# Four graph layers in one kernel: the degrees of the setup counted from sign matrices, and a fill left out of the first scatter

### Which function is being tuned?

```python
def segment_mean_parts(src, dst, n):
    # L0: mean over the edges that end at a node, with the node itself counted
    cnt0 = segment_sum(ones(E), dst, n) + 1.0
    # L1: messages are summed by src
    counts = maximum(segment_sum(ones(E), src, n), 1.0)
    # L3: mean over the edges that end at a node
    deg = maximum(segment_sum(ones(E), dst, n), 1.0)

x = layernorm(x + L0(x, edges, edge_weight))     # sums by dst, twice
x = layernorm(x + L1(x, edges))                  # sums by src
x = layernorm(x + L2(x, edge_attr, edges))       # sums of edge_attr by dst
x = layernorm(x + L3(edges, edge_type, x))       # sums by dst, twice
```

### Which lines change?

The degrees: `low_hit` is now written by ScalarE as the sign of (node - low + 0.5), which is +1 from the edge's low bits upward and -1 below. The product with `member` gives twice a running count less the group's total; `counts_of` halves it and takes differences of neighbours. The 392 counting products no longer stand in two loops of their own: `counted` puts two of them into each of the 49 batches of places of the first sort, one into each batch of the second sort's member sums, four into each of its batches of places, and the rest behind its step tables. `member` is 296 tiles long instead of 196, used as a ring, so that the second sort's rows can be made beside the first's. The inverse degrees by dst are made after the second sort's places. The record rows and the load of the sorted fields are issued by SP instead of ScalarE. GpSimd's `memset` of `pause` and its drain in each fourth batch are left out.

```diff
 CHUNKS = 7
+PARTS_AT = (0, 13, 25, 37, BATCHES)
+MEMBERS = TILES + K * PARTS_AT[2]
 NO_NODE = 60000.0
...
         low_f = {n: front(f"low_{n}", [P, TILES]) for n in ("dst", "src")}
-        member = front("member", [P, TILES, GROUPS], BF16)
-        pause = front("pause", [P, 100])
+        member = front("member", [P, MEMBERS, GROUPS], BF16)
         row = front("row", [P, ROW_RING, K, FIELDS + D], I32)
+        counts_at = front.at
         in_eight = front("in_eight", [P, 8, GROUPS])
+        counted_to, front.at = front.at, counts_at
+        count = front("count", [GROUPS, ROWS])
+        front.at = counted_to
         ahead = front("ahead", [P, 8, GROUPS])
...
         s_low = sem("s_low")
+        s_lowf = sem("s_lowf")
         s_counted = sem("s_counted")
...
 
+        def member_at(name, tile):
+
+            return (SORTS.index(name) * TILES + tile) % MEMBERS
+
+        def part_of(batch):
+
+            return max(c for c in range(4) if PARTS_AT[c] <= batch)
+
         def reload(engine, name):
...
                 sp.dma_start(tile[tuple(slice(None) for _ in tile.shape)], ap).then_inc(s_win, 16)
+            for b in range(BATCHES):
+                if b >= ROW_RING:
+                    sp.wait_ge(s_scat[b % 4], 64 * (b // 4 - 1))
+                if b == 0:
+                    sp.wait_ge(s_record, 1)
+                for part, ap in attr_parts(b):
+                    sp.dma_start(part, ap).then_inc(s_row[b % ROW_RING], 16)
+                sp.dma_start(row[:, b % ROW_RING, :, 0:FIELDS], record[:, b * K:b * K + K, :]).then_inc(s_row[b % ROW_RING], 16)
             sp.wait_ge(s_bpart, 1)
...
             sp.dma_start(rel_d.rearrange("(p r) d -> p r d", r=11), rel_in[:, :, :]).then_inc(s_relst, 16)
+            reload(sp, "dst")
 
...
             sp.wait_ge(s_relst, 16)
+            sp.wait_ge(s_sorted, 16)
             stage_end(sp)
...
                     held(s_place, b // 7 + 1)
-                if b % 4 == 3:
-                    pool.memset(pause[:, :], 0.0)
-                    pool.drain()
                 held(s_row[b % ROW_RING], rows_in(b))
...
                 dve.drain()
-                dve.tensor_copy(bin_f[:, :], part_i[:, :])
                 dve.tensor_copy(low_f[name][:, :], key_i[:, :])
+                dve.tensor_copy(bin_f[:, :], part_i[:, :])
                 dve.drain()
+                dve.tensor_scalar(low_f[name][:, :], low_f[name][:, :], -1.0, 0.5, ALU.mult, ALU.add).then_inc(s_lowf, 1)
                 for c in range(4):
-                    k = slice(c * BATCHES, (c + 1) * BATCHES)
-                    dve.tensor_tensor(member[:, k, :],
-                                      iota_t[:, 0:GROUPS].rearrange("p (a b) -> p a b", a=1).to_broadcast([P, BATCHES, GROUPS]),
-                                      bin_f[:, k].rearrange("p (k a) -> p k a", a=1).to_broadcast([P, BATCHES, GROUPS]), ALU.is_equal)\
+                    lo, n = K * PARTS_AT[c], K * (PARTS_AT[c + 1] - PARTS_AT[c])
+                    at = member_at(name, lo)
+                    if name == "src" and at < TILES:
+                        dve.wait_ge(s_degree, at + n)
+                    dve.tensor_tensor(member[:, at:at + n, :],
+                                      iota_t[:, 0:GROUPS].rearrange("p (a b) -> p a b", a=1).to_broadcast([P, n, GROUPS]),
+                                      bin_f[:, lo:lo + n].rearrange("p (k a) -> p k a", a=1).to_broadcast([P, n, GROUPS]), ALU.is_equal)\
                        .then_inc(s_member, 1)
...
                         tile = i * K + k
-                        last = dve.tensor_tensor_reduce(out=junk[:, j * K + k, :], in0=member[:, tile, :],
+                        last = dve.tensor_tensor_reduce(out=junk[:, j * K + k, :], in0=member[:, member_at(name, tile), :],
                                                         in1=ps[:, 4 + j % 2, k * GROUPS:(k + 1) * GROUPS], scale=1.0, scalar=0.0,
...
 
-            def lows(name):
+            def counts_of(name):
 
                 n = SORTS.index(name)
-
-                def some(i):
-
-                    for j in range(28):
-                        if not isinstance(i, int) or j >= 4:
-                            dve.wait_ge(s_degree, TILES * n + i * 28 + j - 3)
-                        dve.tensor_scalar(low_hit[:, j % 4, :], node_of[:, :], low_f[name][:, bass.ds(i * 28 + j, 1)], None, ALU.is_equal)\
-                           .then_inc(s_low, 1)
-
-                some(0)
-                with dve.Fori(1, TILES // 28) as i:
-                    some(i)
                 dve.wait_ge(s_counted, n + 1)
+                dve.tensor_scalar(remain[:, :], ps[0:GROUPS, 1 - n, :], 0.5, None, ALU.mult)
+                dve.drain()
+                upto = remain[:, :].rearrange("g (k p) -> g k p", k=K)
+                of = count[:, :].rearrange("g (k p) -> g k p", k=K)
+                dve.tensor_tensor(of[:, 1:K, :], upto[:, 1:K, :], upto[:, 0:K - 1, :], ALU.subtract)
+                dve.tensor_tensor(of[:, 0, 1:P], upto[:, 0, 1:P], upto[:, K - 1, 0:P - 1], ALU.subtract)
+                dve.tensor_tensor(of[:, 0, 0:1], upto[:, 0, 0:1], upto[:, K - 1, P - 1:P], ALU.add)
+                dve.drain()
 
...
 
-                dve.tensor_scalar(degree[:, :], ps[0:GROUPS, 1, :], plus, least, ALU.add, ALU.max)
+                dve.tensor_scalar(degree[:, :], count[:, :], plus, least, ALU.add, ALU.max)
                 dve.drain()
...
 
-            lows("dst")
-            in_parts("l0", 1.0, 1.0)
-            in_parts("l3", 0.0, 1.0)
             members("src", src_i)
             places("src")
+            counts_of("dst")
+            in_parts("l0", 1.0, 1.0)
+            in_parts("l3", 0.0, 1.0)
             step_tables("src")
-            lows("src")
+            counts_of("src")
             in_parts("l1", 0.0, 1.0)
-            dve.tensor_scalar(linked[:, :], ps[0:GROUPS, 1, :], 1.0, None, ALU.min).then_inc(s_parts, 1)
+            dve.tensor_scalar(linked[:, :], count[:, :], 1.0, None, ALU.min).then_inc(s_parts, 1)
             keys_of_tiles("dst")
...
             act.dma_start(rel_in[:, :, :], t["L3_gnn_rel_emb"].rearrange("(p r) d -> p r d", r=11)).then_inc(s_rel_in, 16)
-            for b in range(BATCHES):
-                if b >= ROW_RING:
-                    act.wait_ge(s_scat[b % 4], 64 * (b // 4 - 1))
-                if b == 0:
-                    act.wait_ge(s_record, 1)
-                for part, ap in attr_parts(b):
-                    act.dma_start(part, ap).then_inc(s_row[b % ROW_RING], 16)
-                act.dma_start(row[:, b % ROW_RING, :, 0:FIELDS], record[:, b * K:b * K + K, :]).then_inc(s_row[b % ROW_RING], 16)
-            act.wait_ge(s_cdve, 3)
-            reload(act, "dst")
-            act.wait_ge(s_sorted, 16)
+            act.wait_ge(s_const, 2)
+            for n, name in enumerate(SORTS):
+                act.wait_ge(s_lowf, n + 1)
+                for tile in range(TILES):
+                    i = TILES * n + tile
+                    if i >= 4:
+                        act.wait_ge(s_degree, i - 3)
+                    act.activation(low_hit[:, i % 4, :], node_of[:, :], ACT.Sign, bias=low_f[name][:, tile:tile + 1]).then_inc(s_low, 1)
             stage_end(act)
...
             def four_members(name, chunk):
-                return member[:, bass.ds(chunk * K, K), :].rearrange("p k b -> p (k b)")
+                at = member_at(name, chunk * K)
+                return member[:, at:at + K, :].rearrange("p k b -> p (k b)")
 
...
                 for i in range(BATCHES):
-                    pe.wait_ge(s_member, 4 * n + K * i // BATCHES + 1)
-                    if (K * i + K - 1) // BATCHES > K * i // BATCHES:
-                        pe.wait_ge(s_member, 4 * n + (K * i + K - 1) // BATCHES + 1)
+                    pe.wait_ge(s_member, 4 * n + part_of(i) + 1)
                     h = i % CHUNKS % 2
...
                                      stop=(i >= BATCHES - 2), skip_group_check=True)
-                last.then_inc(s_hist, 1)
+                    if i == BATCHES - 1:
+                        last.then_inc(s_hist, 1)
+                    counted(n)
                 pe.wait_ge(s_summed, n + 1)
...
                               skip_group_check=True).then_inc(s_moved, 1)
+                    counted(2 + 2 * n)
 
...
 
-            def counted(name):
-
-                n = SORTS.index(name)
-                if n:
-                    pe.wait_ge(s_parts, 2)
+            counting = {"upto": 0}
 
-                def some(i):
+            def counted(tiles):
 
-                    for j in range(28):
-                        pe.wait_ge(s_low, TILES * n + i * 28 + j + 1)
-                        pe.matmul(ps[0:GROUPS, 1, :], member[:, bass.ds(i * 28 + j, 1), :].rearrange("p a b -> p (a b)"),
-                                  low_hit[:, j % 4, :], start=(isinstance(i, int) and j == 0), stop=False, skip_group_check=True)\
-                            .then_inc(s_degree, 1)
-
-                some(0)
```

(37 more changed lines are left out.)

### What does the profiler show before the change?

The page is one execution under the profiler, slowest core; times in us unless marked ns, Lnnn a source line. Parts: engine busy times, 40 slices in busy tenths (PEclk is TensorE's granted clock), DMA queues, the critical chain, the costliest instruction groups (busy, mean ns, idle before and its releaser), DMA issues.

```text
span 4244.3 us, 81804 instructions
## 1 busy us (share of the span) xinstructions
PE 3584.1 (84%) x18554; PEld 2227.4 (52%) x18662; DVE 3352.7 (79%) x12759; ACT 2250.4 (53%) x5008; POOL 2938.5 (69%) x3125
## 2 busy tenths in 40 slices
PE   4674999999678999687999999996678775779997
PEld 1221444688234666333899999995234442234553
DVE  8986754466765787744899999998987998887998
ACT  0000367533146888543566666665146774256888
POOL 4765644577676999776566666664675997775887
PEclk7877999999899999899999999998899997999999
DMA  3334567888246888345455555552467884467886
GB/s 86 96 95 66 161 210 238 271 282 259 83 154 234 283 286 278 125 153 198 141 174 168 176 166 175 171 169 81 118 204 237 263 262 154 147 211 263 288 291 227
DMA packets 536151, 811.12 MB, mean 191 GB/s; under 512 B 129245, under 2 KB 184005, under 8 KB 535709
## 3 DMA queue, kind: packets, MB, share of 16 engines
q1 hardware_dynamic: 318844, 532.13, 39.6%
q10 hardware_dynamic: 162769, 169.41, 11.8%
q0 software_dynamic: 54096, 104.47, 8.9%
HBM read 493.49 MB, written 311.41 MB: 190 GB/s over the span
## 4 chain that ended last, share of the span: by engine, by line
PE 51%; DVE 18%; POOL 12%; issue 9%; DMA 5%; DVEq 2%; ACT 1%; POOLq 1%; ACTq 0%; SPq 0%
PE ps L1611 14%; POOL got L722 5%; PE ps L1776 4%; PE ps L1757 4%; PE ps L1758 4%; POOL records_by_dst L672 4%; DVE hit L1087 4%; PE ps L1736 2%; DVE stat L1276 2%; PE ps L1678 2%; PE ps L1677 2%; POOL rstd L757 2%; PE ps L1737 2%; PE ps L1767 2%; PE ps L1644 2%
## 5 line engine op out<-in xcount | busy, mean ns | idle before, releaser
L757 POOL TENSOR_TENSOR rstd<-vare,neg_half 128x4 f32<-128x4 f32 x490 | 550.3, 1123 | 265.7 <-DVE vare L1151 237.1
L1611 PE MATMUL ps<-hit,got 128*128 128x512 bf16 x1148 | 458.8, 400 | 246.4 <-DVE hit L1087 126.1
L1358 ACT ACTIVATE evac<-ps 128x512 f32<-128x512 f32 x392 | 234.1, 597 | 687.4 <-PE ps L1611 667.1
L1611 PE MATMUL ps<-hit,rest 128*128 128x512 bf16 x1148 | 459.4, 400 | 94.5 <-DVE hit L1087 92.1
L722 POOL DMA_INDIRECT got<-nodes_l,sorted_by_dst x392 | 394.4, 1006 | 165.8 <-issue 110.6
L1611 PE MATMUL ps<-hit,tail 128*128 128x512 bf16 x1148 | 457.0, 398 | 1.4 <-issue 0.2
L1611 PEld LDWEIGHTS ps<-hit,got 128*128 x1172 | 118.6, 101 | 588.2 <-issue 493.6
L1179 DVE TENSOR_TENSOR nT<-sums,ps 128x512 f32<-128x512 f32 x392 | 263.4, 672 | 177.6 <-PE ps L1656 121.9
L1343 ACT ACTIVATE ps<-zeros 128x512 f32<-128x512 f32 x588 | 344.3, 598 | 28.9 <-SPq L431 10.6
L722 POOL DMA_INDIRECT got_pair<-in_x,sorted_by_dst x196 | 197.8, 1009 | 199.5 <-PE ps L1611 127.8
L1380 ACT ACTIVATE aff<-ps,shift,rstd 128x128 f32<-128x128 f32 x784 | 290.7, 447 | 1.0 <-POOL shift L773 0.9
(11 more groups left out here) (282 smaller groups left out, 10342.1 us busy)
## 6 DMA issues: line engine op xcount, KB each, us to landing
nodes_l<-xout SPq DMA_DIRECT2D x196, 256.0 KB, 3.2
xin<-nodes_l SPq DMA_DIRECT2D x196, 256.0 KB, 3.5
sums<-sums_l SPq DMA_DIRECT2D x196, 256.0 KB, 2.9
sums_l0a<-evac_pair ACTq DMA_DIRECT2D x98, 256.0 KB
sums_l<-evac_pair ACTq DMA_DIRECT2D x98, 256.0 KB
sums<-sums_l0a SPq DMA_DIRECT2D x98, 256.0 KB
sums_l0b<-evac ACTq DMA_DIRECT2D x98, 256.0 KB
sums<-sums_l0b SPq DMA_DIRECT2D x98, 256.0 KB
```

The costliest lines, as they stand in the source:

```text
L757: pool.tensor_tensor(rstd[:, n, at, :], vare[:, n, at, :], neg_half[:, :], ALU.pow)\
L1358: act.activation(w.evac[h][:, slot, :], ps[:, BANKS * h + g % BANKS, :], ACT.Copy).then_inc(s["out"].sem, 1)
L1611: last = pe.matmul(into, part.rearrange("p a d -> p (a d)"), w.hit[:, i % w.hits, :], start=False, stop=False, skip_group_check=True)
```

### What were the times without the change?

| | us |
|---|---|
| median of three runs | 4245.79 |
| lowest and highest | 4240.31, 4248.95 |
| the profiled execution | 4246.29 |
| its span | 4244.3 |
| busy: PE, DVE, ACT, POOL | 3584.1, 3352.7, 2250.4, 2938.5 |

### Did it help?

Change in run time: -0.48%.

| us | before | after |
|---|---|---|
| median | 4242.21 (10 runs, 4239.51 to 4248.95) | 4223.7 (9 runs, 4214.39 to 4229.8) |
| span of the profiled execution | 4244.3 | 4216.9 |
| first comparison of the first edge window | 373.48 | 348.05 |
| from there to the end of the span | 3870.8 | 3868.9 |
| busy: DVE, ACT | 3352.7, 2250.4 | 3240.9, 2490.3 |

The ratio after to before is 0.9952, 95% interval 0.9942 to 0.9962: some 20 us faster, between 16 and 25. In the two profiled executions all but 2 us of the difference lie in the setup, which is 373.48 - 348.05 = 25.4 us shorter. The median shows less than these two single executions, inside a spread of 15 us among the runs after.

The account below looks back on a forecast made before the run. The prediction took the degrees' path, ending near 349 us behind the scatter's 343, to bound the setup. With the setup 20 us shorter than 369 us and later stages unchanged, it gave 4226 us, between 4213 and 4245.

Parts of the forecast that it names:

- the scatter sets the end of the setup: Before the first edge window, GpSimd's 196 record scatters run to 351.7 us and the sorted records' load ends at 368.8 us.
- the fills are worth 28 us: In GpSimd's scatters, leaving out twelve fills with their drains saves 2.36 us each, 28 in all.
- The sort's path: GpSimd's scatters and the load of sorted records would end near 343 us, a gain of 26.
- the first scatter comes 2 us later: At the scatter's start, first places may come 2 us later, as TensorE puts two counting products into each batch.
- the degrees' path ends near 349 us: In the setup, degree counting on ScalarE ends near 349 us, behind the scatter's path, and sets the end.
- The signs: ScalarE's 392 hit tiles of the degrees, begun at 50 us, take 0.62 us each, 243 us.
- ScalarE runs at TensorE's pace: In the degree counts, only four hit tiles are held, so ScalarE has to keep TensorE's pace.
- the 55 us of standing still: ScalarE stands still 55 us, by estimate, while second-sort members, its prefix and three inverse degrees are made.
- The sum: Whole kernel: setup 20 us shorter than the 369 us of before; 4226 us predicted.
- the stages behind the setup keep their times: After the setup, the later stages keep their instructions and their times.
- each sign takes 0.80 us: On ScalarE, two semaphores make each sign 0.80 us; degrees end at 419 us, kernel takes 4296 us; slower given 0.10.

### Why the time was as predicted, and which steps were not

The main cause: twelve drains, with a small fill each, stood in GpSimd's 196 scatters, and those scatters with the load behind them set the end of the setup. Ten of them stretched one step each from 1.26 to 3.78 us. With the fills and drains alone left out, and the degrees counted as before, the kernel took 4218.7 us where the kernel before took 4244.51 (ratio 0.9936, interval 0.9919 to 0.9952); with all the rest of the change made and the fills and drains kept it took 4251.17 us (1.0016, interval 1.0006 to 1.0026). With the drains kept and only the fills left out of the kernel before, one execution took 4242.92 us and ten of its twelve steps still 3.77 to 3.83 us, so it is the drain that costs.

- **That the scatter sets the end of the setup: right.** The first comparison of the first edge window waits for the load of the sorted fields in the kernel before (368.8 us) and in the kernel after (343.34 us).
- **That the fills are worth 28 us: right, with two misses that cancel.** From the first scatter to the last it was 291.98 us and is 263.87, 28.1 us less. The forecast counted twelve steps at 2.36 us, read off the first and shortest one; ten others cost 2.52 us each, and the one that fell among VectorE's member blocks only some 0.5. The sort's path was forecast to end near 343 us; it ended at 343.34.
- **That the first scatter comes 2 us later because TensorE puts counting products between the places: the size was right, the reason was not.** It came 2.6 us later, and from the first read of a place to the first scatter only 0.4 us were added. The rest lies before the first read of a place. There one member block of VectorE took 7.39 us instead of 5.16, beside GpSimd's square of the relation embeddings, which took 2.67 us where it had taken 7.45. With the square held back until the blocks were made they were short again, but an early product of the records took 2.67 us instead of 0.51, and the first scatter came only 0.12 us sooner; so the square as the cause is read from rows and not shown by a run. Part of the 2.6 us is spread as well: in the kernel before without its fills and drains the first scatter started at 58.36 us, and without the fills alone at 57.94, where the kernel before itself has 57.46.
- **That the degrees' path ends near 349 us and becomes the one that sets the end: missed.** It ended at 342.5 us, 0.85 us before VectorE went on with the sorted keys. The start was forecast at 50 us and was 54.1, as the places came later. The signs were forecast at 392 x 0.62 = 243 us; four were made ahead and 388 took 0.613 us each, 238 us. ScalarE's stops and the inverse degrees at the end were put at 55 us; they were 23.4 + 9.0 + 10.9 us and a tail of 6.9 us, 50 us. So 54.1 + 238 + 50 = 342.5, where the forecast's own terms add up to 348. That ScalarE runs at TensorE's pace held for the three stops alone: TensorE's counting products waited 35.3 us in all for signs. A forecast on two paths 6 us apart was decided by terms that were estimates, and the 55 us of standing still had been put at that size without a working.
- **The sum.** The setup was forecast 20 us shorter and is 25.4 us shorter in the profiles; the medians differ by 18.5 us and the ratio stands for 16 to 25 us. The forecast time was 2 us from the median, and that it came so near is in part luck: with the sort's path at the end, as it turned out, its own terms give a gain of 26 us and 4220 us, and the runs after spread over 15 us. That the stages behind the setup keep their times fits the profiled executions of all six kernels: from the first comparison to the end they took 3866.7 to 3872.8 us.
- **That each sign takes 0.80 us, the strongest way to a slower kernel:** it did not come, since a sign with both its semaphores kept 0.613 us from start to start. The 0.80 had no row behind it.

Why 122 us less of comparisons on VectorE bought nothing: before, VectorE had finished the degrees at 338.7 us and then stood 30 us until the sorted fields came. Its busy time fell by 112 us and ScalarE's rose by 240, and the degrees still ended 3.8 us later, as ScalarE takes 0.613 us from tile to tile, where VectorE took 0.31 (196 tiles from 110.7 to 171.8 us). The Trainium skill, in "Perfetto Trace Analysis", section "Optimizing Scalar/DVE Operations", ties moving work from VectorE to ScalarE to VectorE being saturated; the trace agrees in the negative, by the 30 us in which VectorE waited here. What the move leaves is a path of degrees with 0.85 us to spare; with the fills and drains left out and the degrees kept on VectorE it had 0.58.

What stays open: the 5 us between the gain in the two profiled executions, 25.4 us, and that of all runs, some 20, whose interval ends at 25; whether the rest of the change costs something behind the setup, since by the ratios it costs some 7 us, where the first comparison came 3.9 us later with the fills and 1.8 us later without them, and the intervals allow that nothing more is there; and what GpSimd's drain waits for.

### What carries over to other kernels?

When a change has two parts, price each on the path that sets the end before adding them up: here a few lines of waiting on the limiting engine were the whole gain, and a rewrite that freed 112 us of another engine gained nothing, because that engine was not on this path and had been waiting 30 us at the end. When the limiting path is shortened, look up when the next path ends; it gives how much of the gain can be kept, and here it was 30 us for a cut of 28. A drain between asynchronous issues of the engine that limits is read from the step between two issues, not from the busy time of what stands there.

### What did the runs show of the hardware?

A drain on GpSimd between two scatters cost 2.5 us of its time, with or without the 0.20 us fill in front of it: against 1.26 us for a plain step, the step was 3.63 to 3.85 us with the fill and 3.70 to 3.83 us without, where no member block of VectorE ran beside it. The drain that fell among the member blocks added only some 0.5 us.

GpSimd's scatters were held up while VectorE built the member blocks of the second sort. Four steps took 20.44 us there in the kernel after, where four plain ones take 5.04, and 20.44 us again with the fills and drains put back into it. GpSimd and VectorE by time, in the kernel after:

```profile
130.92 0.96 POOL L696 DMA_INDIRECT records_by_dst<-row,place_dst  x1 [0.30 <-issue]
132.19 5.23 POOL L696 DMA_INDIRECT records_by_dst<-row,place_dst  x1 [0.30 <-issue]
137.72 4.67 POOL L696 DMA_INDIRECT records_by_dst<-row,place_dst  x1 [0.30 <-issue]
142.69 4.66 POOL L696 DMA_INDIRECT records_by_dst<-row,place_dst  x1 [0.30 <-issue]
147.66 4.67 POOL L696 DMA_INDIRECT records_by_dst<-row,place_dst  x1 [0.30 <-issue]
152.63 0.96 POOL L696 DMA_INDIRECT records_by_dst<-row,place_dst  x1 [0.30 <-issue]
```

```profile
131.14 20.36 DVE L882 TENSOR_TENSOR member<-iota_t,bin_f 128x5096 bf16<-128x5096 f32 x4
```

Four scatters take 4.66 to 5.23 us instead of 0.96, one for each block: some 15 us of the path that sets the end, still there after the change. The Trainium skill, in "SBUF — State Buffer", section "SBUF: two separate sides", says that VectorE and GpSimd share one pair of ports as a lock: of a VectorE instruction with two inputs in SBUF and a GpSimd instruction that reads SBUF, the one that starts first holds it to its end, and the other waits. The trace agrees: a scatter of 4.66 us lasts nearly as long as a block of 5.05. GpSimd's square of the relation embeddings and the member block beside it, first in the kernel before and then in the kernel after:

```profile
28.75 5.15 DVE L857 TENSOR_TENSOR member<-iota_t,bin_f 128x4802 bf16<-128x4802 f32 x1
28.84 7.45 POOL L701 TENSOR_TENSOR rel_sq<-rel_in 91x1408 f32<-91x1408 f32 x1 [25.18 <-DMA rel_in<-in_L_gnn_rel_emb]
```

```profile
28.93 2.67 POOL L722 TENSOR_TENSOR rel_sq<-rel_in 91x1408 f32<-91x1408 f32 x1 [25.26 <-DMA rel_in<-in_L_gnn_rel_emb]
29.12 7.39 DVE L882 TENSOR_TENSOR member<-iota_t,bin_f 128x4704 bf16<-128x4704 f32 x1
```

Before, the block started first and the square lasted 7.45 us; after, the square started first, took 2.67 us, and the block lasted 7.39.
